# Row biases of layer 1 copied into PSUM by ScalarE instead of added by GpSimd

**Profile.** The page is one execution under the profiler, slowest core; times in us unless marked ns, Lnnn a source line. Parts: engine busy times, 40 slices in busy tenths (PEclk is TensorE's granted clock), DMA queues, the critical chain, the costliest instruction groups (busy, mean ns, idle before and its releaser), DMA issues.

```text
span 616.3 us, 9661 instructions
## 1 busy us (share of the span) xinstructions
PE 576.6 (94%) x3486; PEld 448.1 (73%) x3486; DVE 413.6 (67%) x1012; ACT 329.6 (53%) x582; POOL 177.2 (29%) x196
## 2 busy tenths in 40 slices
PE   7899999999998699999896988999999999998997
PEld 3667676676764479999765776887878877896776
DVE  6788799899884645645679859945688376752420
ACT  5766675675666235766154438525565257533541
POOL 6223132452643735556421240014101130001100
PEclk9999999999999989999998979999999999999999
DMA  4475641442200647751401000000000000000000
GB/s 140 160 278 196 250 135 45 145 127 74 77 27 2 189 136 256 240 203 56 130 1 35 2 0 0 1 1 2 18 1 1 1 1 17 1 2 0 18 0 18
DMA packets 32543, 45.96 MB, mean 75 GB/s; under 512 B 4336, under 2 KB 18160, under 8 KB 32240
## 3 DMA queue, kind: packets, MB, share of 16 engines
q1 hardware_dynamic: 29904, 40.30, 19.9%
q0 software_dynamic: 2304, 4.74, 2.2%
q10 hardware_dynamic: 288, 0.31, 0.1%
HBM read 26.09 MB, written 19.24 MB: 74 GB/s over the span
## 4 chain that ended last, share of the span: by engine, by line
PE 72%; DVE 13%; ACT 7%; issue 5%; POOL 2%; DMA 1%; DVEq 0%; ACTq 0%; POOLq 0%; SPq 0%
PE ps L2204 7%; PE ps L1812 6%; PE ps L1828 5%; PE ps L2226 5%; PE ps L2119 5%; PE ps L1840 5%; PE ps L2227 4%; PE ps L2307 4%; PE ps L2303 4%; PE ps L2304 4%; PE ps L2230 4%; DVE pm L1172 3%; PE ps L2220 2%; PE ps L1815 2%; PE ps L2104 2%
## 5 line engine op out<-in xcount | busy, mean ns | idle before, releaser
L1172 DVE TENSOR_REDUCE pm<-ps 128x4 f32<-128x512 f32 x160 | 102.7, 684 | 16.8 <-PE ps L1812 9.4
L761 ACT ACTIVATE PT<-ps 128x384 f32<-128x384 f32 (+1 forms) x192 | 92.1, 527 | 31.5 <-PE ps L1828 29.0
L634 POOL TENSOR_SCALAR_AFFINE_SELECT PT<-PT 128x512 f32<-128x512 f32 x64 | 40.1, 639 | 115.6 <-ACT PT L761 115.5
L1812 PE MATMUL ps<-KP,QS 128*128 128x512 f32 x160 | 67.6, 437 | 1.8 <-ACT VR L741 0.7
L1828 PE MATMUL ps<-QM,KP 128*128 128x512 f32 (+3 forms) x256 | 65.1, 328 | 0.4 <-ACT PT L761 0.4
L1828 PEld LDWEIGHTS ps<-QM,KP 128*128 128x128 f32 x256 | 42.9, 189 | 18.2 <-ACT PT L761 10.2
L671 POOL DMA_INDIRECT ytok_dram<-zero,rowS x40 | 41.2, 1030 | 34.9 <-DVE zero L1479 24.4
L608 POOL TENSOR_TENSOR rstd<-veps,mhalf 128x4 f32<-128x4 f32 x11 | 12.7, 1154 | 112.6 <-DVE veps L1083 111.2
L1608 DVE TENSOR_TENSOR_SCAN zero<-decay,OG 128x512 f32<-128x512 f32 x32 | 42.0, 1314 | 1.1
L1840 PE MATMUL ps<-PT,V 128*32 128x128 f32 (+3 forms) x512 | 41.5, 439 | 0.0
L973 ACT ACTIVATE hF<-ps,cols 128x512 f32<-128x512 f32 x16 | 11.0, 688 | 55.9 <-PE ps L2307 55.9
(11 more groups left out here) (345 smaller groups left out, 1413.5 us busy)
## 6 DMA issues: line engine op xcount, KB each, us to landing
qk_dram<-HL SPq DMA_DIRECT2D x8, 512.0 KB, 3.8
W<-in_eW SPq DMA_DIRECT2D x16, 256.0 KB, 4.8
QS<-qk_dram SPq DMA_DIRECT2D x15, 256.0 KB, 2.7
KP<-qk_dram SPq DMA_DIRECT2D x60, 64.0 KB
xs_dram<-zero SPq DMA_DIRECT2D x4, 645.0 KB, 3.8
XS<-xs_dram SPq DMA_DIRECT2D x8, 322.5 KB, 3.0
qk_dram<-HL SPq DMA_DIRECT2D x8, 256.0 KB, 4.0
ytok_dram<-zero SPq DMA_DIRECT2D x4, 512.0 KB, 4.6
```

The lines of the kernel that those rows point to most:

```text
L634: g.affine_select(out=diag, in_=diag, pattern=[[0, 4], [1, P]], compare_op=ALU.is_ge, fill=0.0, base=0, channel_multiplier=-1).then_inc(se ...
L761: act.activation(PT[:, i, a:z], bank[ROWB + n % KEYB][:, 0:z - a], ACT.Exp, scale=float(DK) ** -0.5).then_inc(exp_done, 1)
L1172: v.tensor_reduce(pm[:, t, k, :], bank[n % ROWB].rearrange("p (i n) -> p i n", n=P), AXX, ALU.max).then_inc(row_free[n % ROWB], 1)
L1812: mm = pe.matmul(to, QS[:, G % 2, t * P:(t + 1) * P], KP[:, G % 3, k, :, :].rearrange("p i n -> p (i n)"), start=True, stop=t != k)
```

**Timings so far.**

| | before |
|---|---|
| median of three runs | 619.7 us (617.17 to 621.14) |
| time of the profiled execution | 618.03 us |
| its span | 616.3 us |
| TensorE matmul busy | 576.6 us (94%) |
| VectorE busy | 413.6 us (67%) |
| ScalarE busy | 329.6 us (53%) |
| GpSimd busy | 177.2 us (29%) |
| mean granted TensorE clock | 0.986 of full |

**Task.**

```python
def _L1_attn_ref(x, ...):           # x is 4 x 512 x 128
    y = _layernorm(x, ln1_g, ln1_b)
    q, k, v = proj(Wq, bq), proj(Wk, bk), proj(Wv, bv)
    g = sigmoid(y @ Wg + bg)
    # state = decay * state + k * v ; out = g * q * state * scale
    o = outs @ Wo + bo
    x2 = x + o
    h = _layernorm(x2, ln2_g, ln2_b)
    ff = gelu(h @ W1 + b1) @ W2 + b2
    return x2 + ff
...
x = x + _L1_attn_ref(_layernorm(x), ...)
```

**Patch.** ScalarE gets a new step, `seed_rows`, which writes the bias row, broadcast over 128 partitions and four tiles, into bank 5 before the "wo" and before the "w2" product of each batch, eight times in all. The first matmul of these products no longer starts a new sum, it adds to what stands in the bank. GpSimd's `add_bo` and `add_b2` are dropped with their semaphores. The kept input stands in one of two buffers in turn, `xnL` and `ubo`, and VectorE adds the "wo" product to it in place. The 25 matmuls that keep TensorE busy ahead of layer 1 write bank 5 instead of bank 0.

```diff
-        u = xnL
+        kept_input = (xnL, ubo)
...
-            def add_bo(c):
-
-                g.wait_ge(u_done, c + 1)
-                g.tensor_tensor(ubo[:, :, :], u[:, :, :],
-                                rows[:, ROW["bo"]:ROW["bo"] + 1, :].to_broadcast([P, TB, P]), ALU.add).then_inc(ubo_done, 1)
-
-            def add_b2(c):
-
-                xc = X[:, c * TB:(c + 1) * TB, :]
-                g.wait_ge(u_done, c + 1)
-                g.tensor_tensor(xc, xc, rows[:, ROW["b2"]:ROW["b2"] + 1, :].to_broadcast([P, TB, P]),
-                                ALU.add).then_inc(xb_done, 1)
...
             low_half(TURNED["a", 0], aT)
-            add_bo(0)
-            add_b2(0)
             rsqrt1(1)
...
                 low_half(TURNED["x2", c], aT2)
-                if c + 1 < NB:
-                    add_bo(c + 1)
-                    add_b2(c + 1)
                 rsqrt(varC, rsC, 2 * c + 2)
...
+            def seed_rows(what, c):
+
+                row = ROWED[what, c]
+                if row:
+                    act.wait_ge(row_done, row)
+                bias = ROW[{"wo": "bo", "w2": "b2"}[what]]
+                act.activation(tiles(bank[5]), rows[:, bias:bias + 1, :].to_broadcast([P, TB, P]), ACT.Copy).then_inc(rows_seeded, 1)
...
             for f in range(LF):
                 vgq(0, f)
+                if f == 5:
+                    seed_rows("wo", 0)
             attn_in(1)
             vgq(1, 0)
             vgq(1, 1)
             residual_in(0)
+            seed_rows("w2", 0)
             first_ffn(0)
...
                 gate(b)
+                seed_rows("wo", c)
                 vgq(c, EARLY[c])
...
                 residual_in(c)
+                seed_rows("w2", c)
                 if more:
                     vgq(c + 1, 0)
                 first_ffn(c)
...
             def input_kept(c):
-                v.wait_ge(ubo_done, c)
-                input_apply(c, 0, u).then_inc(u_done, 1)
+                input_apply(c, 0, kept_input[c % 2])
...
                 v.wait_ge(row_full, row + 1)
-                v.wait_ge(ubo_done, c + 1)
-                v.tensor_tensor(ubo[:, :, :], tiles(bank[5]), ubo[:, :, :], ALU.add).then_inc(row_done, 1)
+                kept = kept_input[c % 2]
+                v.tensor_tensor(kept[:, :, :], tiles(bank[5]), kept[:, :, :], ALU.add).then_inc(row_done, 1)
                 v.wait_ge(row_done, row + 1)
-                ln_stats(lambda t: ubo[:, t, :], link, varC)
-                v.wait_ge(xb_done, c + 1)
-                v.tensor_tensor(rx, ubo[:, :, :], X[:, c * TB:(c + 1) * TB, :], ALU.add).then_inc(rx_done, 1)
+                ln_stats(lambda t: kept[:, t, :], link, varC)
+                v.tensor_tensor(rx, kept[:, :, :], X[:, c * TB:(c + 1) * TB, :], ALU.add).then_inc(rx_done, 1)
...
-                row = ROWED[what, c]
-                if row:
-                    pe.wait_ge(row_done, row)
+                pe.wait_ge(rows_seeded, 2 * c + (1 if what == "wo" else 2))
                 for f in range(n):
                     pe.wait_ge(ready_sem, first + f + 1)
                     for t in range(TB):
                         mm = pe.matmul(bank[5][:, t * P:(t + 1) * P], src[:, f, t * P:(t + 1) * P], w[:, f, :],
-                                       start=(f == 0 and t == 0), stop=(f == n - 1), skip_group_check=True)
+                                       start=False, stop=(f == n - 1), skip_group_check=True)
                 mm.then_inc(row_full, 1)
...
-            stay_awake(25)
+            stay_awake(25, 5)
```

More of the change, by code:

```diff
@@ L367, in build @@
         combined = sem("combined")
-        var1, rs1, u_done, xp_done = sem("var1"), sem("rs1"), sem("u_done"), sem("xp_done")
+        var1, rs1, xp_done = sem("var1"), sem("rs1"), sem("xp_done")
         varC, rsC, xnC = sem("varC"), sem("rsC"), sem("xnC")
-        ubo_done, xb_done, rx_done = sem("ubo_done"), sem("xb_done"), sem("rx_done")
+        rows_seeded, rx_done = sem("rows_seeded"), sem("rx_done")
         t_full, t_high, t_done, t_low = sem("t_full"), sem("t_high"), sem("t_done"), sem("t_low")
@@ L1630, in residual @@
                 v.wait_ge(row_full, row + 1)
-                v.wait_ge(ubo_done, c + 1)
-                v.tensor_tensor(ubo[:, :, :], tiles(bank[5]), ubo[:, :, :], ALU.add).then_inc(row_done, 1)
+                kept = kept_input[c % 2]
+                v.tensor_tensor(kept[:, :, :], tiles(bank[5]), kept[:, :, :], ALU.add).then_inc(row_done, 1)
                 v.wait_ge(row_done, row + 1)
-                ln_stats(lambda t: ubo[:, t, :], link, varC)
-                v.wait_ge(xb_done, c + 1)
-                v.tensor_tensor(rx, ubo[:, :, :], X[:, c * TB:(c + 1) * TB, :], ALU.add).then_inc(rx_done, 1)
+                ln_stats(lambda t: kept[:, t, :], link, varC)
+                v.tensor_tensor(rx, kept[:, :, :], X[:, c * TB:(c + 1) * TB, :], ALU.add).then_inc(rx_done, 1)
             def residual_apply(c):
-                ln_apply(lambda t: ubo[:, t, :], lambda t: xn[:, t, :], rsC, 2 * c + 1, xnC)
+                ln_apply(lambda t: kept_input[c % 2][:, t, :], lambda t: xn[:, t, :], rsC, 2 * c + 1, xnC)
             def second(c):
@@ L1701, in _ @@
             v.wait_ge(rs_half, 3)
-            input_apply(0, 0, u).then_inc(u_done, 1)
+            input_apply(0, 0, kept_input[0])
             v.wait_ge(ys_out[1], 16 * ST * E // 2)
@@ L2156, in expert, with stay_awake @@
                     mm.then_inc(y_full, 1)
-            def stay_awake(n):
+            def stay_awake(n, at=0):
                 for _ in range(n):
-                    pe.matmul(tiles(bank[0]), identr[:, :], spare, start=True, stop=True)
+                    pe.matmul(tiles(bank[at]), identr[:, :], spare, start=True, stop=True)
             pe.wait_ge(xs_in[0], 16)
```

**Effect.** The edit hardly moved the run time (-0.31%).

Over 17 runs each, the kernel after took 617.47 us (616.31 to 618.65) against 619.64 us (616.91 to 621.35) before: ratio 0.9969, 95% interval 0.9956 to 0.9981. It is faster by about 0.3%. In a second set of 12 runs, beside 23 of before, it took 616.98 us against 618.74 us, ratio 0.9978 (0.9960 to 0.9996).

The account below looks back on a forecast made before the run. The prediction took TensorE's queue to bound layer 1. Removed additions about nothing, five copies in slack nothing, three behind the gates 1.7 us less 0.3 us slack: 1.4 us (0.2%) slower, 621.0 us, between 617.5 and 624.0 us.

Parts of the forecast that it names:

- The dropped additions are worth nothing: GpSimd's two additions per batch: TensorE does not wait there, VectorE idles 2.57 us after the stretched scan; removal worth about nothing.
- The five copies in slack cost nothing: ScalarE's copies in batch 0 and ahead of the four second row products, 0.57 us apiece, fall where ScalarE waits for TensorE.
- The three copies behind the gates: Copies between gate and projection's eviction lengthen TensorE's wait by 0.57 us each: 1.7 us, less 0.3 us slack, 1.4 us.
- That nothing else moves: Implicit in the sum for layer 1: removal counted about nothing in all batches, leaving only the copies' 1.4 us.

**Why the prediction was wrong.**

The forecast was 621.0 us, 1.4 us slower; the kernel became faster by about 2 us (619.64 to 617.47 us).

**The dropped additions are worth nothing: right, by a reading that was partly wrong.** The forecast took the second addition (`b2`, 2.23 us) to have stretched VectorE's scan. It was the first (`bo`), which started 0.16 us ahead of the scan; the second started inside the scan and was held up by it. The conclusion stood. With GpSimd's additions alone left out and all waits kept, the kernel took 618.05 us beside 618.05 us of before. VectorE's instructions beside them were shortened, the scan of the third batch from 2.12 to 1.22 us, but VectorE idled longer behind them (4.52 instead of 2.57 us).

**The five copies in slack cost nothing: right where it was read.** In the third batch ScalarE still waited 0.24 us for TensorE behind its copy, where it had waited 0.42 us.

**The three copies behind the gates lengthen TensorE's wait by 0.57 us each, 1.4 us in sum: right in the traces.** The waits for the eviction grew from 2.7 to 4.3 us, the stretch from the first to the last gate from 203.23 to 204.58 us; with the copies moved behind the first hidden product it was 203.26 us. With three idle VectorE instructions added to the changed kernel, which takes away the effect below, the kernel took 620.21 us beside 618.05 us of before: a loss of 2.2 us, 1.1 to 3.3 us by its interval. The 1.4 us forecast lie in it, but so does 0.4 us from a second place, in batch 1, where VectorE's row operations met GpSimd's low half and took 2.12 instead of 1.12 us. Whether moving the copies shortens the whole time was not decided: that kernel took 615.92 us, a ratio to before of 0.9974, the changed one 617.47 and 616.98 us, ratios of 0.9969 and 0.9978.

**That nothing else moves: this step failed.** The sum put what is removed at nothing because it treated the removal as one of GpSimd's work alone. It also took waits out of VectorE's program, and in the trace VectorE now pauses for 0.46 us in batch 1, slice 0, without waiting for anything shown. So VectorE's next scan starts at 355.22 us, behind the start of GpSimd's low half (355.13 us; the step that forms the low part of a turned input) and not ahead of it. Before, the scan went first and the low half took 2.02 us; after, it took 1.27 us. TensorE needs this low half at once: its wait fell from 1.57 to 0.83 us, and the stretch up to the first gelu from 47.99 to 46.93 us.

**That GpSimd's low half now goes ahead of VectorE's scan in batch 0's feed-forward part is the main cause of the gain.** In eight traces the stretch from layer 1's first eviction up to the first gelu was 47.88 to 47.99 us in the four in which the scan had the upper hand and 46.92 to 47.12 us in the four in which the low half had it. Three semaphore increments more on VectorE in its idle time removed the pause, the low half took 2.02 us again, and the gain was gone (620.21 us, ratio 1.0036; 0.9969 and 0.9978 without them). The kernel before, with 0.87 us of useless reductions on VectorE ahead of that scan, had the low half at 1.27 us and took 617.34 us beside 618.74 us, ratio 0.9969 (0.9947 to 0.9991). One run does not fit in: with a single reduction of 0.55 us there the kernel before took 616.04 us beside 618.05 us, ratio 0.9970, but in its one trace both started within 0.01 us and the low half took 2.28 us. Whether its faster executions had the other order is not shown.

On who is held up, the Trainium skill, SBUF — State Buffer, section "SBUF: two separate sides", says that VectorE's operations with two SBUF inputs and GpSimd's share a pair of ports under an exclusive lock: whoever starts first keeps it for the whole instruction. The traces agree: low half and scan took 1.27 us and 2.27 us with the low half first, 2.02 us and 1.22 us with the scan first, so one of the two kept its full speed. Which one started first can't always be told: in the trace in which the starts lie 0.01 us apart, the one recorded second, the scan (1.23 us), was not held up.

**The clock goes the same way.** In the pair of profiled executions the granted clock fell from 2.4 to 1.2 GHz behind TensorE's idle stretches there; it averaged 0.65 over 357 to 366 us before and 0.81 after, and the stretch from the first gelu to the first gate fell from 16.84 to 15.83 us. This pair alone doesn't tie it to the order: with the additions left out and the scan first the clock was 0.81 there too, and the stretch 15.70 us. Over all executions the mean granted clock was 0.987 for before (31 and 23 runs), 0.988 with the additions out (10 runs) and 0.986 with the three increments added (10 runs), against 0.991 in both sets of runs of the kernel after, 0.990 for the kernel before with 0.87 us of reductions and 0.993 for the one with the copies moved. So the kernels with the low half first have the higher clock; that the shorter wait brings it about was argued, not tested. Within before, runs at 0.985 took 618.5 us on average and runs at 0.996 took 616.8 us, so this share of the clock is worth (0.991 - 0.987) x 1.7 / 0.011 = 0.6 us, an estimate; a straight line through all executions of each set gives 0.24 us per 0.001, so 1.0 us.

**What stays open.** The order (about 1 us up to the first gelu) and that clock (0.6 to 1.0 us), less 1.35 us of copies, make 0.3 to 0.7 us, and the profiled pair about 0.7 us, of 2.2 and 1.8 us between the medians. The two kernels that differ by three idle instructions lie 0.6 to 0.7%, or 3.6 to 4.1 us, apart by their ratios to before (1.0036 against 0.9978 and 0.9969). The order (0.95 us), the second place (0.4 us) and their clocks (0.991 and 0.986, 0.8 to 1.2 us) cover 2.2 to 2.6 us of that. The direction and its switch are shown; the size is not fully accounted for. That the pause is the loading of VectorE's code was argued from the run with three more instructions and from an instruction transfer that sat at 351.5 to 352 us without the pause and at 354 to 354.5 us with it; no trace assigns that transfer to VectorE. The times speak for it: in all four traces that show such a pause, one of them of 0.51 us at another place, an instruction transfer of the same queue starts 0.66 to 0.67 us behind the pause's end. The Trainium skill, Runtime: NRT & Kernel Launch, section "Instruction fetch mechanics", states that an engine fetches its program in blocks while it runs and that the cost of crossing from one to the next is mostly hidden; if this pause is such a crossing, here it is one of 0.46 us in plain sight.

**What to carry to other kernels.**

Where two engines hold each other up, the start times decide who pays: if they lie close together (0.26 us here), a change anywhere upstream can flip them. Before forecasting a small change, look for such near ties ahead of a wait of the bounding engine (here 354.70 against 354.96 us), and count every instruction that leaves a program, also waits. And to tell a change's own worth from such a flip, run it once with its instruction count put back: here that kernel was slower than before, as the copies were forecast to make it, and the order of two instructions had hidden it. Then look in the trace for what else moved: here a second meeting of the same two engines, worth 0.4 us, had flipped as well.

**What the runs showed of the hardware.**

- A pause of 0.46 us on VectorE without a releaser, at the same instruction in all three traces of kernels with the shortened program, and not there in the five others: three semaphore increments some 50 us earlier switch it off. An instruction transfer starts 0.67 us behind its end.
- A scan and a GpSimd operation that start within 0.01 us of each other: the scan took its usual 1.23 us, the other 2.28 us, though the record puts its start first.
- Executions of one kernel differ in good part by the granted clock: of before, one at 0.980 took 621.23 us and those at 0.996 took 616.8 us on average; at 0.985 alone, though, they still spread from 617.84 to 620.32 us.
